# Moving seven PSUM copies from VectorE to ScalarE, and two weight blocks of a threshold ahead of the attention loop

### Which function is being tuned?

```python
xn = _layernorm(x, axis=-1)                       # x: (8, 2048, 1024), one sample per core
# attention: 16 heads of 64, two-valued mask by position, softmax
q = xn @ Wq.T; k = xn @ Wk.T; v = xn @ Wv.T
attn = einsum('bhqd,bhkd->bhqk', q, k) * scale * pmask
s = einsum('bhqk,bkhd->bqhd', softmax(attn), v)
# feed-forward with ternary weights
gamma = mean(abs(W))                              # one number per weight matrix
Wq1 = clip(round(W / (gamma + 1e-5)), -1, 1)      # W1: (4096, 1024), W2: (1024, 4096)
h = relu(xn @ Wq1.T + b1)
g = silu(h @ Wq2.T + b2)
x = x + s * g
```

### What was edited?

Seven of the 32 numerator copies, those of the steps 0 to 6, run on ScalarE as a copy activation between the two exponentials of a group; the later ones stay on VectorE. Waits for numerators go to a new semaphore for these seven. The first two blocks of W1 for the threshold are asked for on the same queue as x, behind its chunks 6 and 10, and their four absolute sums stand behind the last normalising, ahead of the copy of the last K unit. The 28 other sums of W1 are spread over groups 0 to 18 (before: 32 over 0 to 19), and those of W2 begin one group earlier.

```diff
--- before.py
+++ after.py
@@ -45,6 +45,7 @@
 F_OF = {u: i for i, u in enumerate(FFN)}
 THR_AT = (20, 56)
 FFN_FROM = 24
+NACT = 7
 
 
 def build_slots():
@@ -109,11 +110,12 @@
     _n[_u in ON_ACT] += 1
     EV_AT[_u] = _n[_u in ON_ACT]
 
-GAM_AT = {}
+EARLY = (6, 10)
+GAM_AT = {-1: list(range(2 * len(EARLY)))}
+for _i in range(2 * NGAM - 2 * len(EARLY)):
+    GAM_AT.setdefault((2 * _i) // 3, []).append(2 * len(EARLY) + _i)
 for _i in range(2 * NGAM):
-    GAM_AT.setdefault((5 * _i) // 8, []).append(_i)
-for _i in range(2 * NGAM):
-    _g = 21 + (9 * _i) // 8
+    _g = 20 + (9 * _i) // 8
     GAM_AT.setdefault(_g + (_g % 8 == 0), []).append(2 * NGAM + _i)
 NQZ = len(FFN) // 4
 
@@ -144,7 +146,7 @@
 
 
 
-STAGE = []
+STAGE = [("gam", i // 2) for i in GAM_AT[-1] if i % 2 == 0]
 for _g in range(NGR + 2):
     STAGE += [("gam", i // 2) for i in GAM_AT.get(_g, []) if i % 2 == 0]
     if below_at(_g) is not None:
@@ -289,7 +291,7 @@
     p_hu, p_hpv, p_hd = sem("p_hu"), sem("p_hpv"), sem("p_hd")
 
     a_sg, a_lnv, a_rs, a_xn, a_v = sem("a_sg"), sem("a_lnv"), sem("a_rs"), sem("a_xn"), sem("a_v")
-    a_exp, a_ln, a_rc, a_u = sem("a_exp"), sem("a_ln"), sem("a_rc"), sem("a_u")
+    a_exp, a_n, a_ln, a_rc, a_u = sem("a_exp"), sem("a_n"), sem("a_ln"), sem("a_rc"), sem("a_u")
 
     v_c, v_sg, v_st, v_mv, v_xh = sem("v_c"), sem("v_sg"), sem("v_st"), sem("v_mv"), sem("v_xh")
     v_u, v_n, v_s, v_t = sem("v_u"), sem("v_n"), sem("v_s"), sem("v_t")
@@ -306,8 +308,22 @@
         if on_a:
             e.wait_ge(a_u, max(on_a))
 
+    def wait_numerators(e, itp):
+
+        if itp < NACT:
+            e.wait_ge(a_n, itp + 1)
+        else:
+            e.wait_ge(v_n, itp - NACT + 1)
+
 
     def sync_program(e):
+        def for_threshold(i):
+            src = (w1d if i < NGAM else w2d)[256 * (i % NGAM):256 * (i % NGAM + 1), :]
+            if i >= GR:
+                e.wait_ge(v_gam, 2 * (i - GR + 1))
+            e.dma_start(out=gam[i % GR][:], in_=src.rearrange("(b p) n -> p b n", p=128)
+                        ).then_inc(d_gam[i % GR], 16)
+
         for tc in range(KC):
             if tc >= XR:
                 e.wait_ge(v_xh, tc - XR + 1)
@@ -318,14 +334,13 @@
                 e.dma_start(out=ipwt[:], in_=ipwd[:]).then_inc(d_ipw, 16)
                 e.dma_start(out=b1r[:], in_=b1d[:]).then_inc(d_b1, 16)
                 e.dma_start(out=b2r[:], in_=b2d[:]).then_inc(d_b2, 16)
+            if tc in EARLY:
+                for_threshold(EARLY.index(tc))
 
         for kind, i in STAGE:
             if kind == "gam":
-                src = (w1d if i < NGAM else w2d)[256 * (i % NGAM):256 * (i % NGAM + 1), :]
-                if i >= GR:
-                    e.wait_ge(v_gam, 2 * (i - GR + 1))
-                e.dma_start(out=gam[i % GR][:], in_=src.rearrange("(b p) n -> p b n", p=128)
-                            ).then_inc(d_gam[i % GR], 16)
+                if i >= len(EARLY):
+                    for_threshold(i)
             else:
                 qi, j = i // 16, i % 16
                 row = (qi * 8 + j % 8) * 128
@@ -516,7 +531,7 @@
             rows = slice(64 * r, 64 * r + 64)
             if r == 0:
                 if j == 0 and itp >= 1:
-                    e.wait_ge(v_n, itp)
+                    wait_numerators(e, itp - 1)
                 if g == HP // 2 * TS * 8:
                     wait_out_of_psum(e, [("V", tc) for tc in range(KC)])
                 if g >= 1:
@@ -559,7 +574,7 @@
 
             n = 2 * (NITP - 1) + k
             if k == 0:
-                e.wait_ge(v_n, NITP)
+                wait_numerators(e, NITP - 1)
                 e.wait_ge(v_q, n + 2)
             for q in range(4):
                 mm = e.matmul(bank(4)[32 * q:32 * q + 32, :], ones[:, 0:32],
@@ -685,6 +700,12 @@
                          in_=PS[:, 1024 * r:1024 * r + 1024].rearrange("p (k c) -> p k c", k=2), func=AF.Exp,
                          scale=0.125, bias=-4.0).then_inc(a_exp, 1)
 
+        def numerators(itp):
+            e.wait_ge(p_pv, (itp + 1) * KC)
+            if itp >= 2:
+                e.wait_ge(v_s, itp - 1)
+            e.activation(out=un[itp % 2][:], in_=bank(4), func=AF.Copy).then_inc(a_n, 1)
+
         def ln_den(itp):
             e.wait_ge(p_d, itp + 1)
             e.activation(out=lnd[:], in_=bank(4 if itp == NITP - 1 else 2), func=AF.Ln).then_inc(a_ln, 1)
@@ -713,6 +734,8 @@
                 out_of_psum(SLOT[g - 2])
             if g < NGR:
                 exps(0, g)
+                if g % 8 == 1 and 1 <= g // 8 <= NACT:
+                    numerators(g // 8 - 1)
                 if den_at(g) is not None:
                     ln_den(den_at(g))
                 exps(1, g)
@@ -876,7 +899,7 @@
         def attended(itp):
             hp, qs = itp // TS, itp % TS
             e.wait_ge(a_rc, itp + 1)
-            e.wait_ge(v_n, itp + 1)
+            wait_numerators(e, itp)
             e.tensor_tensor(out=s_of[hp][:, qs * 512:(qs + 1) * 512], in0=un[itp % 2][:],
                             in1=rcp[:], op=ALU.mult).then_inc(v_s, 1)
 
@@ -911,6 +934,8 @@
                 out_of_psum(("K", 0, tc // 4 - 1))
                 if tc == 6:
                     out_of_psum(("Q", 0))
+        for i in GAM_AT[-1]:
+            absolute_sum(i)
         out_of_psum(("K", 0, TS - 1))
         for g in range(NGR + 2):
             if g - 2 in THR_AT:
@@ -919,7 +944,7 @@
                 out_of_psum(SLOT[g - 2])
             if g >= 5 and g % 4 == 1:
                 four_sum(g // 4 - 1)
-            if g >= 9 and g % 8 == 1:
+            if g > 8 * NACT + 1 and g % 8 == 1:
                 numerators(g // 8 - 1)
             if g >= 13 and g % 8 == 5:
                 attended(g // 8 - 1)
```

### What does the profiler show before the change?

One profiled execution on the slowest core, in us unless ns is written; L12 is line 12 of the kernel. 1 busy time (PEld: TensorE's weight loads), 2 busy tenths in 40 slices (PEclk: granted clock), 3 DMA queues, 4 the chain that ended last, 5 costly groups with the idle time before them and its releaser, 6 DMA issues.

```text
span 948.9 us, 34454 instructions; the slowest of 8 cores (943.0 to 948.9 us)
## 1 busy us (share of the span) xinstructions
PE 897.5 (95%) x13428; PEld 558.8 (59%) x13428; DVE 743.5 (78%) x1077; ACT 657.9 (69%) x777; POOL 27.4 (3%) x54
## 2 busy tenths in 40 slices
PE   2899887999899999999999999999999999999997
PEld 1447565665466666666666666666666665444443
DVE  3859889999778888877777888788777888632677
ACT  2568666887687877788888778778888875133322
POOL 0000000000000000000000000000000000100500
PEclk9999899999999999999999999999999999999999
DMA  9488795655221121111111211211101111531794
GB/s 211 149 216 264 221 295 148 224 184 183 72 58 48 46 48 47 47 37 35 48 47 36 58 47 47 47 47 46 37 25 47 47 47 47 162 128 67 198 326 165
DMA packets 30716, 100.84 MB, mean 106 GB/s; under 512 B 3680, under 2 KB 3680, under 8 KB 30304
## 3 DMA queue, kind: packets, MB, share of 16 engines
q1 hardware_dynamic: 20800, 75.56, 23.9%
q0 software_dynamic: 5152, 14.68, 7.3%
q10 hardware_dynamic: 4608, 8.39, 2.4%
HBM read 96.52 MB, written 8.39 MB: 111 GB/s over the span
## 4 chain that ended last, share of the span: by engine, by line
PE 84%; DVE 7%; issue 4%; DMA 2%; ACT 1%; DVEq 0%; SPq 0%; ACTq 0%
PE PS L375 43%; PE PS L366 15%; PE PS L506 12%; PE PS L531 11%; DVE arena L817 3%; DMA arena<-xP 2%; PE PS L551 2%; PE PS L462 1%; DVE arena L862 1%; DVE arena L757 1%; ACT arena L684 1%; PE PS L424 1%; DVE arena L769 0%; DVE arena L788 0%; PE PS L453 0%
## 5 line engine op out<-in xcount | busy, mean ns | idle before, releaser
L375 PE MATMUL PS<-arena 64*64 64x512 bf16 x8128 | 691.4, 379 | 10.2 <-DVE arena L788 2.8
L684 ACT ACTIVATE arena<-PS 128x1024 bf16<-128x1024 f32 x512 | 512.9, 1023 | 107.4 <-PE PS L506 102.5
L375 PEld LDWEIGHTS PS<-arena 64*64 64x64 bf16 x8128 | 403.5, 107 | 143.8 <-issue 21.7
L531 PE MATMUL PS<-arena 64*64 64x512 bf16 x2048 | 316.5, 379 | 12.7 <-DVE arena L844 9.5
L506 PE MATMUL PS<-arena 64*64 64x512 bf16 x2048 | 303.7, 378 | 0.2
L862 DVE TENSOR_TENSOR arena<-arena 128x1024 bf16<-128x1024 bf16 x256 | 174.6, 683 | 24.7 <-ACT arena L684 24.7
L531 PEld LDWEIGHTS PS<-arena 64*64 64x64 bf16 x2048 | 125.2, 107 | 54.1 <-issue 25.3
L506 PEld LDWEIGHTS PS<-arena 64*64 64x64 bf16 x2048 | 120.5, 106 | 53.3 <-issue 28.7
L366 PE MATMUL PS<-arena 128*128 128x512 bf16 x656 | 147.8, 379 | 0.0
L366 PEld LDWEIGHTS PS<-arena 128*128 128x128 bf16 x656 | 64.0, 98 | 77.7 <-issue 0.8
L869 DVE TENSOR_TENSOR arena<-arena 128x1024 bf16<-128x1024 bf16 x128 | 88.6, 692 | 13.4
(11 more groups left out here) (49 smaller groups left out, 375.6 us busy)
## 6 DMA issues: line engine op xcount, KB each, us to landing
arena<-w1b SPq DMA_DIRECT2D x16, 1024.0 KB, 6.5
arena<-w2b SPq DMA_DIRECT2D x16, 1024.0 KB, 5.6
arena<-w1b SPq DMA_DIRECT2D x32, 512.0 KB, 4.1
arena<-w2b SPq DMA_DIRECT2D x32, 512.0 KB, 3.3
arena<-xP SPq DMA_DIRECT2D x16, 512.0 KB, 4.4
arena<-xT POOLq DMA_DIRECT2D x32, 256.0 KB, 10.1
outT<-arena ACTq DMA_DIRECT2D x32, 256.0 KB, 4.2
arena<-wvb POOLq DMA_DIRECT2D x2, 1024.0 KB, 14.4
```

What stands on the lines that cost most here:

```text
L375: mm = e.matmul(bank(BANK[u])[64 * m:64 * m + 64, :], stationary[c][rows, 64 * m:64 * m + 64], moving[c][rows, :], start=(r == 0 and c == ...
L531: mm = e.matmul(bank(4)[64 * hh:64 * hh + 64, :], vt[rows, col:col + 64], pt[g % PR][rows, 1024 * k + 512 * hh:1024 * k + 512 * hh + 512], ...
L684: e.activation(out=pt[g % PR].rearrange("p (k h c) -> p k h c", k=2, h=2)[:, :, r, :], in_=PS[:, 1024 * r:1024 * r + 1024].rearrange("p (k ...
```

### How fast was the old version?

| | before |
|---|---|
| time, median of 3 runs | 952.13 us (950.94 to 953.14) |
| profiled execution, its own time | 950.57 us |
| its span, slowest core (all cores) | 948.9 us (943.0 to 948.9) |
| TensorE matmuls busy | 897.5 us (95%) |
| VectorE busy | 743.5 us (78%) |
| ScalarE busy | 657.9 us (69%) |
| absolute sums (L817), 64 | 76.2 us, 1211 ns each |
| first absolute sum starts, last one starts | 70.2 us, 249.0 us |

### What was predicted before the run?

VectorE, in program order, was taken to set the pace from 95 to 143 us. Less work there, 8.7 us, plus 3 us for waits and clock, minus 2 us of costs, made about 10 us: 942 us, range 934 to 949.

### Did it help?

The kernel now needs 0.77% less time.

The kernel takes 944.9 us (median) instead of 952.13 us; the ratio is 0.9923 with a 95% interval of 0.9895 to 0.9952, so 7.2 us are won, and the interval reaches from 4.6 to 10.0 us. Run again beside the kernel before on one chip, the change gave a ratio of 0.9903 (0.9867 to 0.9939). Runs in which the clock of one die was held down are left out of every comparison here.

A forecast was written before the change was run, and what follows sets the result against it.

The forecast's parts named there:

- What bounds the stretch: From 95 to 143 us: VectorE, busy 40.98 of 48 us, sets the pace in program order, and TensorE waits for it.
- Seven copies, 4.2 us of work: Seven numerator copies, about 0.6 us each in the pipeline, leave VectorE for ScalarE, where it waits for TensorE anyway: 4.2 us.
- The waits and the clock, 3 us: TensorE's three waits for the copy, 9.5 us, and the clock behind them shrink, overlapping the work saved: 3 us added.
- The four early sums, 4.5 us, free: Four absolute sums, 4.5 us, go into VectorE's 6.15 us hole waiting for the last K projection, at no cost.
- Costs of 1 us each: About 1 us for x's chunks behind two 1 MB blocks, 1 us for ScalarE's longer queues before the second half's exponentials.
- The other side, 955 us: Early blocks delay x's chunks some 5 us each, ScalarE's numerator wait holds up exponentials: near 955 us; slower given 0.08.

The follow-up runs named there:

- second set: Whole change run again beside the kernel before: 0.9903, mean span 939.0 us against 947.9; with an added waiting VectorE sum at the seven copies' old places: 0.9950, 942.7 us.

### Why was the prediction right, and what it mis-sized?

The forecast was 942 us, 10 us less than before, and the change brought 7.2 us at first and 8.9 us by the mean of the cores' spans in a second set: right in direction and near in size. The main cause of the gain is the handover of the numerators, not the work taken off VectorE. Of the two parts of the change the seven copies brought more, 7.3 us by the mean span when moved alone (947.8 to 940.5 us). With the seven copies on ScalarE and an equally long piece of work put in their places on VectorE, which waits for nobody, the kernel still won 5.7 us (942.1 us, ratio 0.9924).

- **What bounds the stretch.** It was said that VectorE, in program order, sets the pace from 95 to 143 us, since it was busy 41 of 48 us. That was only half of it. VectorE was also idle, and part of that idle time came from TensorE: from 72 to 262 us on core 0, 6.2 us in four waits for the last product ahead of the copy. With the copies on ScalarE and nothing else changed, both sides' waits at the copy vanished and 7.3 us were won.
- **Seven copies, 4.2 us of work.** This term of the sum failed: the copies' work on VectorE was worth 1.6 us (942.1 us with the work kept, 940.5 us without; with the scatter of four runs each, anything from about 0 to 3 us), not 4.2 us.
- **The waits and the clock, 3 us.** TensorE's three waits for the copy, 9.5 us, and the lower clock behind them were held to overlap with the work, so only 3 us were added for them. The term was too small. It measured 5.7 us, in two parts. The first is TensorE's wait for the copy: 2.4 us (947.8 to 945.4 us, with the copies on ScalarE and a sum on VectorE in their places that is as long as a copy and waits for TensorE as the copy did). In one profiled execution each, the stretch ahead of the first threshold was 3.4 us shorter (74.1 to 70.7 us) and the rest of the loop 1.2 us longer. The second part is VectorE's own wait for TensorE: 3.3 us (945.4 us with that wait, 942.1 us without), all of it behind the first threshold. The forecast had no term for the second, though the profile of the kernel before named it in the view that was read. The first brought far less than the 9.5 us that were read, in part because TensorE then waited for VectorE's sum just ahead of the copy's old place: averaged over the cores, 8.8 us of waits for the copy went, 3.8 us for that sum came, and TensorE's waits in all fell by 2.4 us (21.5 to 19.1 us). How much of either part the clock made up was not measured apart.
- **The four early sums, 4.5 us, free.** They were to fill the 6.15 us in which VectorE waits for the last K projection ahead of the loop. They lie there as foreseen, and that idle time fell to 1.64 us. But with the early blocks and the new spread of the sums alone the kernel won 2.9 us (947.8 to 944.9 us): less work on VectorE isn't time won one for one here either.
- **Costs of 1 us each.** One was for x's chunks, held up behind the two early blocks. It may be there, but isn't settled: up to 72 us VectorE waited for x's transfers 14.9 us in the mean of the four kernels without the early requests and 15.7 us in that of the four with them (one profiled execution each, two cores that lay some 10 us behind left out), with a scatter of 1.3 to 1.6 us from core to core. The other was for ScalarE's longer queue. It was not measured by itself; the copies took 0.60 us each there, and no engine's wait is put down to them.
- **The other side, 955 us,** did not come: the two blocks were feared to delay x's chunks by some 5 us each, and the waits for x's transfers grew by no more than those 0.8 us in the mean.

So two errors went against each other: too much for the work (8.7 us, measured 1.6 for the copies and 2.9 for the sums), too little for the handover (3 us, measured 5.7). That the total came so near is in part luck.

The Trainium skill, "TensorEngine Tiling (Array Packing)", Performance Considerations, PSUM Bottleneck, advises to use both ScalarE and VectorE to empty PSUM. The runs agree, with 7.3 us for seven copies; but they show that most of the gain came from where in an engine's order the copy stands, and only 1.6 us from sharing the work.

Left open: what TensorE waits for in the kernel after where the profile names no releaser (5.9 us in four waits ahead of its filling on the slowest core), whether the two parts of the change add up fully, and whether another place for the copies in VectorE's own order would have won as much as moving them to ScalarE; no run tried it.

### What carries over to other kernels?

When an instruction hands a PSUM bank from TensorE back to TensorE, look at both directions of its waits: who waits for it, and what its own engine waits for ahead of it. Here the copy among unrelated work cost twice, 2.4 us as a late copy for the consumer and 3.3 us as a blocked queue for all that stood behind it; what helped was to put it on an engine that waits for the same producer anyway. Expect less than the wait that you read: when it goes, the consumer may wait for the instruction that stood just ahead. To tell work from order, move the instruction and leave an equally long dummy in its place, first without its wait and then with it.

### What did the runs show of the hardware?

The copy of 128x512 float32 from PSUM to bf16 took 0.59 to 0.61 us on ScalarE and 0.68 to 0.69 us on VectorE (medians on core 5 of the kernel after: 603 and 684 ns). From the table in the Trainium skill, "VectorE: DVE Perf Modes", the TRN2 errata, one works out estimates of 0.57 us ((172 + 512) / 1.2 GHz) and 0.66 us ((120 + 512) / 0.96 GHz): the order agrees, and the measured medians lie 4 to 6% higher.

A gap on TensorE was not always followed by the lower clock. On core 5 of the kernel after, waits of 1.90 us (ending at 152.09 us) and 2.17 us (ending at 169.76 us) stood ahead of stretches with a mean granted clock of 0.72:

```profile
152.00:158.00 6.00, 5.91 (x80) 3.85 (x84) 5.89 (x8) 2.21 (x3) 0.53 (x1) 0.72 0.14 27
...
170.00:176.00 6.00, 6.00 (x85) 3.71 (x81) 3.87 (x5) 3.01 (x4) 0.00 (x0) 0.72 0.50 174
```

while core 4 of the same execution had a wait of 2.99 us ending at 167.55 us and kept the full clock from the first threshold to the second (the clock is the number behind POOL's):

```profile
138.24:245.70 107.46, 96.84 (x1669) 69.36 (x1668) 101.73 (x134) 86.32 (x104) 1.06 (x2) 1.00 0.52 173
```

So a wait's price in clock can't be read from its length alone; it has to be read from the clock's column. From the first threshold to the second core 5 took 113.0 us and core 4 107.5 us.
